# Channels outside and heads inside in the message product, and a reordered VectorE step, in a graph-attention kernel

**Trace summary.** How to read it: one execution, slowest core, us unless ns; L and a number is a source line. 1 busy time by engine, 2 the same in 40 slices (tenths; PEclk the granted TensorE clock), 3 DMA queues, 4 the chain that set the end, 5 groups by cost and what they waited for, 6 DMA issues and landing times. The chain is left out here.

```text
span 7165.0 us, 172653 instructions
## 1 busy us (share of the span) xinstructions
PE 5823.4 (81%) x39803; PEld 4591.0 (64%) x39803; DVE 4571.8 (64%) x12911; ACT 3369.3 (47%) x8069; POOL 4776.0 (67%) x4738
## 2 busy tenths in 40 slices
PE   3688888898766577777777877876889999999997
PEld 2667777777764366666677767773555555666666
DVE  4344455555567577888889999995444555555554
ACT  2334444445444345555556666652334444444442
POOL 0677777777772377777777777642777777777760
PEclk7787888899887676777778787777999999999999
DMA  2455565566544666666666666656455555555552
GB/s 79 126 142 146 150 155 156 157 167 170 126 92 112 203 186 185 187 191 192 196 195 199 199 199 197 193 147 172 107 109 112 115 119 119 121 123 122 122 118 62
DMA packets 1111078, 1069.51 MB, mean 149 GB/s; under 512 B 399272, under 2 KB 882780, under 8 KB 1110068
## 3 DMA queue, kind: packets, MB, share of 16 engines
q1 hardware_dynamic: 934900, 646.58, 33.1%
q0 software_dynamic: 175168, 411.90, 23.4%
HBM read 892.39 MB, written 165.49 MB: 148 GB/s over the span
## 5 line engine op out<-in xcount | busy, mean ns | idle before, releaser
L792 POOL DMA_INDIRECT ring_multi<-kv_rows,src_cols x1564 | 1772.1, 1133 | 630.3 <-issue 478.9
L1153 POOL DMA_INDIRECT ring_pool<-pool_rows,src_cols x1564 | 1481.6, 947 | 644.3 <-issue 459.7
L1153 POOL DMA_INDIRECT ring_single<-h_rows,src_cols x1564 | 1480.9, 947 | 563.2 <-issue 463.5
L993 PE MATMUL ps_q_multi<-query_multi,onehotT_multi 128*128 128x128 bf16 x5856 | 537.7, 258 | 562.6 <-DVE prod_multi L905 559.7
L993 PEld LDWEIGHTS ps_q_multi<-query_multi,onehotT_multi 128*128 128x128 bf16 x5856 | 449.9, 117 | 656.4 <-issue 653.3
L1316 ACT ACTIVATE row_single<-ring_single 128x512 f32 x488 | 308.2, 632 | 1150.8 <-POOLq L1144 729.1
L1316 ACT ACTIVATE row_pool<-ring_pool 128x520 f32 x488 | 309.2, 634 | 1127.3 <-POOLq L1144 1110.7
L982 PE MATMUL ps_d_multi<-message_multi,onehot 128*128 128x136 f32 x3904 | 731.2, 346 | 0.0
L871 DVE TENSOR_TENSOR x_rows<-ring_multi,term_multi 128x1024 f32<-128x1024 f32 x488 | 593.6, 1216 | 166.0 <-POOLq L783 150.9
L1233 DVE CUSTOM_DVE_ANT_0 masked_single<-mask_single,ps_s_single,start_single 128x512 f32<-128x512 bf16 x488 | 364.6, 747 | 500.2 <-PE ps_s_single L1264 436.0
L982 PEld LDWEIGHTS ps_d_multi<-message_multi,onehot 128*128 128x128 f32 x3904 | 670.6, 251 | 0.8 <-issue 0.2
(11 more groups left out here) (222 smaller groups left out, 12259.9 us busy)
## 6 DMA issues: line engine op xcount, KB each, us to landing
term_multi<-edge_terms SPq DMA_DIRECT2D x488, 256.0 KB
edge_terms<-edge_term SPq DMA_DIRECT2D x391, 256.0 KB
dst_pool<-in_dst_rows SPq DMA_DIRECT2D x488, 128.0 KB
dst_multi<-in_dst_rows SPq DMA_DIRECT2D x488, 128.0 KB
dst_single<-in_dst_rows SPq DMA_DIRECT2D x488, 128.0 KB
query_multi<-query_parts SPq DMA_DIRECT2D x488, 96.0 KB
cols<-query_cols SPq DMA_DIRECT2D x488, 64.0 KB
ring_pool<-pool_rows,src_cols POOLq DMA_INDIRECT x1564
```

The lines of the kernel that those rows point to most:

```text
L792: pool.indirect_dma_start(out=ring[:, u, j, :], out_offset=None, in_=g.kv_rows, in_offset=bass.IndirectOffsetOnAxis(ap=g.src_cols[:, c:c + ...
L993: i = T_.matmul(ps_q[n % 2][:, j], onehotT[:, n % TURNED, j], query[:, n % QB, k], start=(k == 0), stop=(k == 2))
L1153: pool.indirect_dma_start(out=ring[:, u, j, :], out_offset=None, in_=rows, in_offset=bass.IndirectOffsetOnAxis(ap=g.src_cols[:, c:c + 1], ...
```

**Old kernel.**

| What | us |
|---|---|
| Time, median of 3 runs (7181.11 to 7182.72) | 7181.92 |
| The profiled execution's own time | 7166.77 |
| Its span in the trace | 7165.0 |
| TensorE busy | 5823.4 (81%) |
| GpSimd busy | 4776.0 (67%) |
| VectorE busy | 4571.8 (64%) |
| ScalarE busy | 3369.3 (47%) |

**Computes.**

```python
key_e = k[src] + e
alpha = jnp.sum(q[dst] * key_e, axis=-1) / jnp.sqrt(jnp.asarray(C, x.dtype))
m = jax.ops.segment_max(alpha, dst, num_segments=N)
p = jnp.exp(alpha - m[dst])
denom = jax.ops.segment_sum(p, dst, num_segments=N)
w = p / (denom[dst] + 1e-16)
msg = (v[src] + e) * w[..., None]
agg = jax.ops.segment_sum(msg.reshape(E, heads * C), dst, num_segments=N).reshape(N, heads, C)
```

**Patch.** The product of values and weights (L886) walks its 128 x 512 elements in another order: for every row of 128 edges, channels are now the outer dimension and heads the innermost one. The weights are so read 17 elements apart and repeated along the channels, the values are read 16 elements apart, and the messages are written 17 apart. Where each element lies in memory stays the same. In VectorE's step, the query-key product moves behind the maximum over the four rows, the addition to the sums moves ahead of the new maximum, and the per-head reduction moves between the new maximum and the subtraction that reads it. The operations and their count are unchanged.

```diff
-                    V.tensor_tensor(out=message[:, m, :, :, 0:HEAD_DIM],
-                                    in0=value(weighed).rearrange("p j (h c) -> p j h c", h=H),
-                                    in1=message[:, m, :, :, HEAD_DIM:HW].to_broadcast([P, J, H, HEAD_DIM]), op=ALU.mult)\
+                    V.tensor_tensor(out=message[:, m, :, :, 0:HEAD_DIM].rearrange("p j h c -> p j c h"),
+                                    in0=value(weighed).rearrange("p j (h c) -> p j c h", h=H),
+                                    in1=message[:, m, :, :, HEAD_DIM:HW].rearrange("p j h c -> p j c h")
+                                    .to_broadcast([P, J, HEAD_DIM, H]), op=ALU.mult)\
                      .then_inc(E["message"].sem, 1)
```

More of the change, by code:

```diff
@@ L900, in _ @@
                                     in1=last.to_broadcast([P, J, H + 1]), op=ALU.mult).then_inc(E["ends"].sem, 1)
[L901 to L905, removed]
                 if has(raised, ITEMS):
@@ L922, in _ @@
                     V.tensor_reduce(peak[:, raised % 2], shown[:, raised % 2].rearrange("p j h -> p h j"), AX.X, ALU.max)                     .then_inc(E["peak"].sem, 1)
+                if has(multiplied, ITEMS):
+                    E["query"].wait(dve, multiplied)
+                    E["kv"].wait(dve, multiplied)
+                    E["alpha"].wait(dve, multiplied - 1)
+                    V.tensor_tensor(out=prod[:], in0=key(multiplied), in1=ps_q[multiplied % 2][:], op=ALU.mult)                     .then_inc(E["prod"].sem, 1)
+                if has(summed, ITEMS):
+                    E["rescaled"].wait(dve, summed)
+                    flat = sums.rearrange("p t c -> p (t c)")
+                    V.tensor_tensor(out=flat, in0=flat, in1=partial[bank], op=ALU.add)                     .then_inc(E["summed"].sem, 1)
                 if has(raised, ITEMS):
@@ L927, in _ @@
                     V.tensor_tensor(out=fresh[:, raised % FRESH], in0=peak[:, raised % 2], in1=kept, op=ALU.max)                     .then_inc(E["fresh_max"].sem, 1)
[L928 to L931, removed]
+                if has(multiplied, ITEMS):
+                    E["prod"].wait(dve, multiplied)
+                    V.tensor_reduce(alpha[:, multiplied % ALPHAS, :, 0:H],
+                                    prod[:].rearrange("p j (h c) -> p j h c", h=H), AX.X, ALU.add)                     .then_inc(E["alpha"].sem, 1)
                 if has(raised, ITEMS):
@@ L935, in _ @@
                     V.tensor_tensor(out=drop[:, raised % 2], in0=kept, in1=fresh[:, raised % FRESH], op=ALU.subtract)                     .then_inc(E["drop"].sem, 1)
[L936 to L939, removed]
         @block.tensor
```

**Forecast.** VectorE was taken to set the pace late in the multi-head stage, GpSimd earlier. 240 items x 0.32 us = 77 us, less a few us for longer gathers: 7,182 - 72 = 7,110 us, range 7,055 to 7,165.

**Effect.** New time over old: 1.0088, so slower.

The kernel got slower: 7250.9 us, median of five runs (7220.92 to 7259.69), against 7182.72 us before, a ratio of 1.0088 with a 95% interval of 1.0066 to 1.0110 (ratios here and below are taken over all runs and are not the quotient of the two medians). The profiled execution took 7259.69 us with a span of 7257.9 us, 92.9 us more than before.

The account below looks back on a forecast made before the run.

Parts of the forecast that it names:

- the layout was taken as neutral: Product of values and weights: 680 ns with its operand repeated innermost, 668 without one, so no penalty to win back.
- The reordering: Multi-head stage, 3,700 to 4,800 us: idle ahead of the new maximum goes, 0.32 us off each of 240 items, 77 us.
- The way it could go wrong: Strided walk costs VectorE 0.34 us an item, lengthens gathers, adds 0.1 us per early item: about 7,210 us; slower 0.13.
- Gathers that get longer when VectorE is denser: Multi-head stage: gathers lengthen beside a denser VectorE (1,098 ns early, 1,183 late), giving back a few us.

**Why the prediction was wrong.**

The main cause: the new walk, which hops 16 or 17 elements at every step, made the product of values and weights take 1,045 ns instead of 680, on each of 488 items. With the walk alone the kernel took 7251.6 us against 7179.21 of the kernel before beside it, and with the new order alone 7116.4. In the whole change the slower product reaches the time through GpSimd: GpSimd waits only 2.1 us for VectorE, but its gathers, which such products hold up, take 131.8 us more than with the new order alone (1892.9 against 1761.1), in a span that is 144.9 us longer.

**The step that failed: the layout was taken as neutral.** The prediction argued from a row of the kernel before: with its operand repeated innermost the product takes 680 ns, and a product of the same size without a repeated operand 668, so there was nothing to win. That much was right, and it speaks against the change. But the prediction then put the new walk at no cost, and the row says nothing about what hopping costs, and no row of that profile had a large operation that hops on every element. In the run with eight forms of the product, every form with at least one hopping stream took 1,013 to 1,042 ns and the one without took 684. The Trainium skill, Vector Engine (DVE) Microarchitecture Reference, section Measured stream behaviour on trn2, states it: a port keeps its full rate only for runs of at least two adjacent 4-byte words that start on an 8-byte boundary, and hopping at every element costs about 0.65 cycle per element on whichever port does it. At the 0.96 GHz of the same section that is an estimate of 347 ns for 512 elements. The trace agrees for a single stream, 329 to 339 ns more. For all three together the page's table has nearly double the time of a contiguous walk; here the measurement decides, 1,042 ns, hardly more than one stream alone.

**The reordering: right in direction and nearly in size, but not where it was expected.** It was to take 0.32 us off each of 240 items from 3,700 us on, where VectorE was taken to set the pace, with the gathers following, and so to bring 72 us. The idle time ahead of the new maximum did go from 34.9 us to 0.0 between 3,700 and 4,200 us, and with the order alone the kernel gained 63 us (ratio 0.9907, 0.9891 to 0.9924). But in the same 500 us VectorE's idle time ahead of the key/value addition rose from 5.6 to 41.7 us, and the items only from 109 to 111. What the order could win was the time that GpSimd had waited for VectorE, 76.5 us, and 71.2 of that lay after 4,300 us. That the 72 us forecast and the 63 measured come out so near each other is in part luck.

**The way it could go wrong: named, and sized too small.** The prediction gave 7,210 us for a walk that costs 0.34 us an item and lengthens the gathers, at 0.1 us for each early item. The walk cost 0.36 us, an early item (2,500 to 3,100 us) took 5.56 us instead of 5.36, and the time was 7250.9. What was missing is that the gain of the order and the cost of the walk can't simply be set against each other. With the slow walk alone VectorE sets the pace late in the stage, GpSimd waits 246.7 us for it, and a gather takes 1,072 ns. With the reordering on top GpSimd waits 2.1 us, its gathers take 1,210 ns, and it sets the pace: 7250.9 against 7251.6 us, the reordering's gain all gone.

**Gathers that get longer when VectorE is denser: seen, not understood.** It is not density but the kind of operation that runs when a gather starts. A gather that starts while VectorE runs an operation with two inputs in SBUF is held until that operation is over, and at times until the next such one is over too: in the trace of the whole change one took 2.53 us instead of 0.95 and ended 0.81 us after the slow product. Over the kernel before, the whole change, each half of it alone and the two kernels with an added operation, all 2,341 gathers of more than 1.15 us end 0.79 to 0.84 us after such an operation. With 0.45 us of multiplication with two SBUF inputs added to each step of the new order, none of it strided, gathers took 1,193 ns and the kernel 7233.65 us; with as long a reduction (0.44 us), which has one input, 1,129 ns and 7181.29 us. So in the new order the slow product costs twice, on VectorE and on GpSimd, and the second part reaches the early part of the stage as well, where VectorE has time to spare. The Trainium skill, SBUF — State Buffer, section Who interferes with whom, says that a VectorE instruction with two SBUF inputs contends with a GpSimd instruction that reads SBUF, and one with at most one does not (outside its two-port modes); the two added operations agree with both halves. The same section infers that a tensor_tensor leaves descriptor generation alone; these gathers, which take their row numbers from SBUF, are held by such operations, 1.3 to 1.7 us beyond their 0.95 in the examples seen, so by the measurement it does not.

What stays open: why just as much is lost to the holds as the reordering wins. It is a matter of when a gather starts. In the whole change 480 gathers start while the key/value addition runs, 314 of them 0.3 to 0.6 us into it, and 450 gathers take more than 1.15 us. With the walk alone it is 403, of which 280 start 0.9 us or more into the 1.22 us and so are hardly held by it, and 245 take more than 1.15 us. Of the long ones 371 end behind the addition and 79 behind the product in the whole change, 116 and 129 with the walk alone. A likely reading is that a VectorE that waits for rows begins its addition at a fixed distance from the next gather, and so hits it nearly every time. No run shifted that distance, so this is argued, not shown.

**What to carry to other kernels.**

A repeated operand of a VectorE operation in float32 cost at most 12 ns of 680 here, beside a product with none (668 ns, one input in PSUM), but a walk that hops 16 or 17 elements every time cost about half of the operation again, whichever stream hopped; before trading one for the other, look for a row that has the hop, or measure one. Where GpSimd issues gathers beside VectorE, count VectorE's operations by their SBUF inputs: adding 0.45 us with two inputs also lengthened the gathers by 67 ns each (1,193 against 1,126), adding 0.44 us with a single input only by 3. The single input was not free for that: it cost 65 us against the new order alone, the two inputs 117. And run the two halves of a change apart: here one was good for 63 us and the other cost 72, and together they cost 68, not 9.

**What the runs showed of the hardware that was not expected.**

- Three hopping streams (1,042 ns) cost hardly more than one (1,013 to 1,023 ns); all contiguous or repeated: 684 ns.
- A gather's time depends on when it starts: 0.95 us when undisturbed, and up to 2.67 us when it starts 0.3 to 0.6 us into the key/value addition. The longest, 2.78 us with the new order alone, started just ahead of the addition. A gather of more than 1.15 us ended 0.79 to 0.84 us after an operation with two inputs in SBUF, in 2,341 cases of 2,341.
- VectorE itself is not slowed by the gathers: the key/value addition takes 1,216 to 1,221 ns on the mean in the kernel before, the whole change, each half alone and both kernels with an added operation.
- The 0.32 us idle time between the small reduction of the peak and the operation that reads it vanishes when two other operations stand between, and the 0.67 us product and its reduction, now with two short operations between them, wait for nothing.
